# Attention's output of six heads kept in SBUF, with 4 KB of descriptor scratch in place of 16 KB

## The chip, the cores and the metric

The kernel runs on the 8 NeuronCores of one Trainium2 chip. Each core has a matmul engine (TensorE, "PE" in the profile, its weight loads "PEld"), VectorE ("DVE"), ScalarE ("ACT"), GpSimd ("POOL") and SyncE ("SP"), an on-chip memory SBUF of 128 partitions, and 16 DMA engines that move data between HBM and SBUF. Transfers are issued from SP, ACT and POOL; those of POOL use descriptors that POOL itself writes into a strip of SBUF, here called the descriptor scratch. The metric is the device time of the slowest core in microseconds, the median of several runs.

## The reference, cut to what matters

```python
xn = layernorm(x)                         # x: 4 sequences x 2048 tokens x 2048
# attention: 16 heads of 128
q, k, v = split(xn @ W_qkv.T)
q, k = rms_norm(rope(q)), rms_norm(rope(k))
att = softmax(causal(q @ k.T / sqrt(128))) @ v
# mixture of experts: 32 experts, 4 of them for each token, hidden 768
w4, e4 = top4(softmax(xn @ gate)); w4 = w4 / w4.sum()
g, u = split(xn @ gate_up[e])
moe = sum over e of w4[e] * ((u * silu(g)) @ down[e])
out = x + att @ W_o.T + moe
```

Weights arrive as float32; the matmuls are in bfloat16. Both the attention and the experts read the same `xn`.

## The kernel before, in words

**Split over cores.** Two cores share a sequence. Each has 1024 tokens of its own (`TOWN`) for queries, experts and output, and recomputes keys and values of all 2048. Every core reads the weights of all 32 experts.

**Stages.** First a layer norm of 16 blocks of 128 tokens, with the routing tables. Then a long middle in which expert steps and attention steps are woven together by `schedule()`: for each expert two blocks of 128 tokens, each with four gate-and-up pieces ("GU") and two down pieces ("DN"); between them, evenly, the attention steps of the heads, 0 to 15: "V", "Q", "S" (scores), "SF" (the last of a head). Then a tail: the output projection, 32 steps "W" (four groups of 512 columns `og`, eight token blocks `tb` each, `pe_w`, line 524), whose result VectorE adds to `resid` (`dve_w`, L1092), and 16 sums of the experts' results from `y4b` (`dve_sum`, L1102), the first of them after W step 11. ACT stores each finished half block (`out<-resid`).

**Weights of the experts.** 192 pieces of 3 MB in float32 land as 1.5 MB of bfloat16 in the five buffers `ring` (L1181, POOL's queue, with a cast on the way). A piece is loaded five pieces ahead, when the second block of an expert has been through the buffer. For each piece there is also an indirect load (L1186) into the same buffer, which finds its rows out of bounds and moves nothing, save where the second block belongs to another expert. The attention's weights go through the four buffers `wring`; those of the output projection also through seven buffers `wend`. POOL also gathers tokens (`xg`) and scatters results (`y_scr<-yb`).

**Attention's output.** For a head `h` and half `g`, `dve_sf` (L1062) multiplies the sum in PSUM by the reciprocal denominator and writes 128 x 512 bfloat16 to one of two small tiles `atst[g]`. SP stores it to HBM (`ao_scr<-atst`, L1299, 128 KB), 32 stores in all; VectorE waits for the store of the head before (`at_st[g]`) before it writes the tile again. After the last expert pieces have landed, SP reloads all of it (L1305) into `attn_out`, 4 MB, which lies where `vbuf`, `kf`, `qf` and other tiles of the attention were:

```python
last = NE * NPC - 3
sync.wait_ge(r_in[last % NR], 16 * (last // NR + 1))
sync.wait_ge(at_st[0], 16 * H)
sync.wait_ge(at_st[1], 16 * H)
sync.dma_start(out=attn_out..., in_=ao_d...).then_inc(ao_in, 16)
sync.dma_start(out=resid..., in_=x_d...).then_inc(res_in, 16)
```

`resid` (8 MB of x, L1307) follows on the same queue, and behind it the loads of `y4b` (2 MB each, L1319): three at first, and each further one when a sum has freed its buffer. The output projection's first step waits for `ao_in`; the first addition on VectorE waits for `res_in`. Four PSUM banks hold steps that VectorE has not added yet.

**SBUF.** All tiles have hand-made addresses from `SB_BASE` = 16512 up to `SB_TOP` = 229344; the 16 KB below are the descriptor scratch.

Of the kernel before, what the change touches and what calls it, by code (L numbers as in the profile page):

```python
# [7 lines left out]
BF16 = mybir.dt.bfloat16  # L8
# [6 lines left out]
P = 128  # L15
D = 2048
H = 16
HD = 128
TOWN = 1024
# [8 lines left out]
NPC = 6  # L28
PW = 6144
NR = 5  # L30
NW = 4
NX = 7
XBUF = [0, 1, 2, 3, 4, 5, 6, 0, 1, 2, 4, 5, 6, 0, 1, 2]
# [3 lines left out]
LN_EPS = 1e-5  # L37
RMS_EPS = 1.1920929e-07

SB_BASE = 16512  # L40
SB_TOP = 229344


# [119 lines left out]


def build_nc():
    nc = bass.Bass("TRN2", target_bir_lowering=False)

    x_d = nc.dram_tensor("x_tiles", [NTS, P, D], F32, kind="ExternalInput")
    watt_d = nc.dram_tensor("watt", [64, P, 2048], F32, kind="ExternalInput")
# [5 lines left out]
    mask_d = nc.dram_tensor("maskm", [2, P, P], BF16, kind="ExternalInput")  # L175
    constb_d = nc.dram_tensor("constb", [4, P, P], BF16, kind="ExternalInput")
    fconst_d = nc.dram_tensor("fconst", [P, 8], F32, kind="ExternalInput")
    ao_d = nc.dram_tensor("ao_scr", [H, P, TOWN], BF16)
    xn_d = nc.dram_tensor("xn_scr", [TOWN, D], BF16)
    y4_d = [nc.dram_tensor(f"y4_scr{i}", [4 * TOWN, D // 2], F32) for i in range(2)]  # L180
    out_d = nc.dram_tensor("out", [NT, P, D], F32, kind="ExternalOutput")
# [1 line left out]
    def at(name, shape, dtype, off):  # L183
        esz = {BF16: 2, F32: 4, U32: 4, I32: 4}[dtype]
        nbytes = int(np.prod(shape[1:])) * esz
        assert SB_BASE + off + nbytes <= SB_TOP, (name, off, nbytes)
        return nc.alloc_sbuf_tensor_at(name, shape, dtype, offset=SB_BASE + off)

    xnT = at("xnT", [P, KD * TSEQ], BF16, 0)
    resid = at("resid", [P, NT * D], F32, 0)  # L190
    RING = 65536
    ring = [at(f"ring{i}", [P, PW], BF16, RING + i * 12288) for i in range(NR)]
    WR = RING + NR * 12288
    wring = [at(f"wring{i}", [P, 2048], BF16, WR + i * 4096) for i in range(NW)]
    AT = WR + NW * 4096
    vbuf = at("vbuf", [P, NTS * 256], BF16, AT)
# [6 lines left out]
    rbln = at("rbln", [P, 512], F32, AT + 22528)  # L203
    rstd = at("rstd", [P, 512], BF16, AT + 24576)
    rope = at("rope_sb", [P, 2 * TSEQ], BF16, AT + 25600)
    attn_out = at("attn_out", [P, H * TOWN], BF16, AT)
    C0 = AT + 33792
    atst = [at(f"atst{i}", [P, 512], BF16, C0 + i * 1024) for i in range(2)]
    M0 = C0 + 2048
# [15 lines left out]
    C1 = M0 + 28160  # L225
# [9 lines left out]
    routec = at("routec_sb", [P, 192], BF16, C1 + 3712)  # L235
    w4 = at("w4", [P, 32], F32, C1 + 4096)
    gateb = at("gateb", [P, KD * 32], BF16, C1 + 4352)
    RT = AT + 8192
    r_w = at("r_w", [P, 256], F32, RT)
    r_eq = at("r_eq", [P, 256], F32, RT + 1024)  # L240
    r_c = at("r_c", [P, 256], F32, RT + 2048)
    r_oh = [at(f"r_oh{j}", [P, 256], F32, RT + 3072 + 1024 * j) for j in range(4)]
    r_m = at("r_m", [P, 256], BF16, RT + 7168)
    r_mc = at("r_mc", [P, 288], BF16, RT + 7680)
    r_mx = at("r_mx", [P, 8], F32, RT + 8256)
# [25 lines left out]
    PA = [ES.enter_context(nc.psum_tensor(f"PA{i}", [P, 512], F32)) for i in range(4)]  # L271
# [28 lines left out]

    w_in = [sem(f"w_in{i}") for i in range(NW)]
    qk_ev = sem("qk_ev")
# [8 lines left out]
    at_st = [sem("at_st0"), sem("at_st1")]  # L311
    ao_in = sem("ao_in")
    res_in = sem("res_in")

    r_in = [sem(f"r_in{i}") for i in range(NR)]
    rx_in = [sem(f"rx_in{i}") for i in range(NR)]
    xg_in = sem("xg_in")
# [7 lines left out]

    def xcols(k, c0, n):
        return xnT[:, k * TSEQ + c0: k * TSEQ + c0 + n]

    def x_half(half, i):
        return xnT[:].rearrange("p (k t) -> p k t", t=TSEQ)[:, 8 * half:8 * half + 8, i * P:(i + 1) * P]  # L330
# [18 lines left out]
    def before(of, i):  # L349
        return max((j for j in range(i) if of(j) == of(i)), default=None)  # L350
# [15 lines left out]
    def w_count(w):  # L366
        return 16 * (w // NW + 1)

    def wo_buffer(j):
        if j % 11 < 4:
            return wring[j % 11], w_in[j % 11], w_count(48 + j % 11 + 4 * (j // 11))
        return wend[j % 11 - 4], we_in[j % 11 - 4], 16 * (j // 11 + 1)
# [13 lines left out]
    def a_read(engine, *key):  # L388
        bank, n = AU[key]
        engine.wait_ge(a_free[bank], n + 1)  # L390
# [18 lines left out]
    def pe_logits(tensor, tb):  # L409
        if tb == 0:  # L410
            tensor.wait_ge(gate_in, 16)
        pe_x_ready(tensor, tb)
        for k in range(KD):
            mm = tensor.matmul(out=PA[3][:, tb * 32:(tb + 1) * 32], lhsT=xcols(k, tb * P, P),
                               rhs=gateb[:, k * 32:(k + 1) * 32],
                               start=(k == 0), stop=(k == KD - 1))
        if tb == NT - 1:
            mm.then_inc(rt_pe, 1)
# [17 lines left out]
    def pe_v(tensor, p, tt):  # L436
        bank, n = AU["V", p, tt]
        w0 = w_piece("V", p, 0)
        if tt == 0:
            for w in (w0, w0 + 1):  # L440
                tensor.wait_ge(w_in[w % NW], w_count(w))
        if n:
            tensor.wait_ge(a_free[bank], n)
        for s in range(2):
            for k in range(KD):
                mm = tensor.matmul(out=PA[bank][:, s * 256:(s + 1) * 256],  # L446
                                   lhsT=xcols(k, (2 * tt + s) * P, P),
                                   rhs=wring[(w0 + k // 8) % NW][:, (k % 8) * 256:(k % 8 + 1) * 256],
                                   start=(k == 0), stop=(k == KD - 1))
        mm.then_inc(a_full[bank], 1)  # L450
# [64 lines left out]
    def pe_w(tensor, og, tb):  # L515
        if (og, tb) == (0, 0):
            tensor.wait_ge(ao_in, 16)
        bank, n = AU["W", og, tb]
        tensor.wait_ge(a_free[bank], n)
        for c in range(H):  # L520
            buf, landed, count = wo_buffer(4 * og + c // 4)
            if tb == 0 and c % 4 == 0:
                tensor.wait_ge(landed, count)
            mm = tensor.matmul(out=PA[bank][:], lhsT=attn_out[:, c * TOWN + tb * P: c * TOWN + (tb + 1) * P],  # L524
                               rhs=buf[:, (c % 4) * 512:(c % 4 + 1) * 512],
                               start=(c == 0), stop=(c == H - 1))
        mm.then_inc(a_full[bank], 1)
# [12 lines left out]
    def pe_piece_in(tensor, b, i):  # L540
        n = NPC * (b // 2) + i
        if b % 2:
            tensor.wait_ge(rx_in[n % NR], 16 * (n // NR + 1))
        else:
            tensor.wait_ge(r_in[n % NR], 16 * (n // NR + 1))
        return ring[n % NR]
# [510 lines left out]
    def dve_sf(vector, h, g):  # L1057
        bank, n = AU["AV", h, g]
        vector.wait_ge(den_rb, 2 * h + g + 1)
        if h >= 1:  # L1060
            vector.wait_ge(at_st[g], 16 * h)
        vector.tensor_tensor(out=atst[g][:], in0=PA[bank][:], in1=rstd[:],  # L1062
                             op=ALU.mult).then_inc(a_free[bank], 1)

    def dve_gate(vector, b, i, q):
# [41 lines left out]
    def run_vector(vector):  # L1107
# [13 lines left out]
        for kind, u, v in SCHED[LEAD:]:  # L1121
            if late is not None:
                if late[0] == "GU":
                    dve_hidden(vector, late[1], late[2], q - 1)
                elif late[0] == "QS":
                    dve_norm(vector, late[1], 5)
                else:
                    dve_sf(vector, late[1], late[2])
                late = None
# [158 lines left out]
    def run_sync(sync):  # L1288
        sync.dma_start(out=fconst[:], in_=fconst_d[:]).then_inc(c_fc, 16)
        sync.dma_start(out=identb[:], in_=constb_d[0]).then_inc(c_id, 16)  # L1290
        for i in range(NTS):
            prev = before(lambda j: XBUF[j], i)
            if prev is not None:
                sync.wait_ge(ln_out, prev + 1)
            sync.dma_start(out=xstage[XBUF[i]][:], in_=x_d[i]).then_inc(x_in[XBUF[i]], 16)
        for h in range(H):
            for g in range(2):
                a_read(sync, "AV", h, g)
                sync.dma_start(out=ao_d[h][:, g * 512:(g + 1) * 512], in_=atst[g][:]).then_inc(at_st[g], 16)  # L1299

        last = NE * NPC - 3
        sync.wait_ge(r_in[last % NR], 16 * (last // NR + 1))
        sync.wait_ge(at_st[0], 16 * H)
        sync.wait_ge(at_st[1], 16 * H)
        sync.dma_start(out=attn_out[:].rearrange("p (h t) -> p h t", t=TOWN),  # L1305
                       in_=ao_d[:].rearrange("h p t -> p h t")).then_inc(ao_in, 16)
        sync.dma_start(out=resid[:].rearrange("p (tb d) -> p tb d", d=D),  # L1307
                       in_=x_d[:].rearrange("tb p d -> p tb d")[:, 0:NT, :]).then_inc(res_in, 16)

        bank, n = MU["DN", NB - 1, 3]  # L1310
        sync.wait_ge(m_full[bank], n + 1)
        sync.wait_ge(y_sc[0], 16 * NB)
        for s in range(2 * NT):
            half, tb = s // NT, s % NT
            if s == 2:
                sync.wait_ge(y_sc[1], 16 * NB)
            if s >= 3:
                sync.wait_ge(cmb_dve, s - 2)
            sync.dma_start(out=y4b[s % 3][:],  # L1319
                           in_=y4_d[half][:].rearrange("(n p j) f -> n p (j f)", p=P, j=4)[tb]  # L1320
                           ).then_inc(y4_in[s % 3], 16)
# [109 lines left out]
```

## Time and profile before

| | |
|---|---|
| Median of 3 runs | 2511.45 us (2508.58 to 2512.48) |
| Span of the profiled execution, slowest core (0) | 2493.4 us |
| Spans of the eight cores | 2451.2 to 2493.4 us |
| Median less span | 18.0 us |
| PE busy | 2093.6 us, 84% |
| DVE, ACT, POOL busy | 940.8, 992.8, 543.6 us |
| Share of the chain that ended last: PE, DMA | 58%, 23% |

The profile records one execution. A span runs from the first to the last instruction of a core; no separate total of the profiled execution is recorded, so what lies around the span is the difference to the median, 18.0 us. The page gives the busy share of every engine in 40 slices, the granted TensorE clock ("PEclk", in tenths), and the mean busy share of the 16 DMA engines. A DMA share near 1 says that the packets of all queues together fill the engines' time. "Waits" says which engine stood idle until which other work ended.

### The profile page before, as it was taken

How to read it: one execution, taken by the hardware profiler on the slowest of the kernel's cores; microseconds unless marked ns; L12 is line 12 of the kernel's file. 1: busy time of each engine (PE TensorE's matmuls, PEld its weight loads, DVE VectorE, ACT ScalarE, POOL GpSimd, SP SyncE). 2: the span in 40 equal slices, each digit the busy share in tenths (PEclk: the TensorE clock that was granted, in tenths of full speed). 3: DMA queues.
4: the chain of work that ended last, by engine and by line, in shares of the span. 5: the costliest groups of instructions: out<-in, count | busy, mean ns of one | idle time of the engine just before them, and what ended most of it. 6: DMA issues, size and time to landing. Idle time of an engine off the chain costs nothing.

```text
span 2493.4 us, 39760 instructions; the slowest of 8 cores (2451.2 to 2493.4 us)
## 1 busy us (share of the span) xinstructions
PE 2093.6 (84%) x12721; PEld 1203.9 (48%) x12899; DVE 940.8 (38%) x2005; ACT 992.8 (40%) x1967; POOL 543.6 (22%) x645
## 2 busy tenths in 40 slices
PE   3479789988898989888898989897988899887691
PEld 3345445644464547444654456444644464443240
DVE  6723342344324432434242423342243324342177
ACT  5833444354425442445344433443353424452000
POOL 0022222222222222222222222222122222222000
PEclk9689999999999999999999999999999999998796
DMA  9989999999999999999999999999989999999999
GB/s 281 197 151 179 172 176 174 178 174 178 178 182 170 180 171 182 167 181 175 183 160 179 179 184 174 165 179 184 177 163 184 169 179 177 183 177 228 266 263 336
DMA packets 109847, 469.78 MB, mean 188 GB/s; under 512 B 49872, under 2 KB 54096, under 8 KB 79952
## 3 DMA queue, kind: packets, MB, share of 16 engines
q0 software_dynamic: 92304, 386.20, 88.0%
q1 hardware_dynamic: 12608, 67.15, 8.4%
q10 hardware_dynamic: 4736, 13.88, 1.4%
q8 instruction: 113, 1.85, 0.3%
q14 instruction: 86, 0.70, 0.1%
HBM read 1373.13 MB, written 83.89 MB: 584 GB/s over the span
## 4 chain that ended last, share of the span: by engine, by line
PE 58%; DMA 23%; DVE 6%; ACT 4%; issue 4%; DVEq 2%; another core or an unknown queue 2%; ACTq 1%; SPq 0%; POOLq 0%
PE PM L556 20%; DMA ring<-wall 17%; PE PA L478 11%; PE PM L578 11%; PE PA L446 8%; DMA y4b<-y_scr 3%; DMA xstage<-x_tiles 2%; DVE resid L1102 2%; PE PM L535 1%; PE PA L511 1%; PE PA L496 1%; PE PA L498 1%; PE PA L524 1%; ACT sl L689 1%
## 5 line engine op out<-in xcount | busy, mean ns | idle before, releaser
L556 PE MATMUL PM<-ring,xT 128*128 128x384 bf16 x4096 | 723.9, 332 | 63.7 <-DMA ring<-wall 51.4
L556 PEld LDWEIGHTS PM<-ring,xT 128*128 128x128 bf16 x4096 | 401.9, 99 | 341.3 <-issue 87.0
L578 PE MATMUL PM<-ring,hT 128*128 128x512 bf16 x1466 | 381.8, 412 | 75.7 <-DVE hT L1164 31.3
L1186 POOL DMA_INDIRECT ring<-wall,widx x192 | 196.5, 1023 | 777.0 <-PE PM L556 414.4
L478 PE MATMUL PA<-xnT,wring 128*128 128x512 bf16 x1506 | 343.8, 379 | 2.1 <-ACT q_sb L658 0.3
L687 ACT ACTIVATE sl<-gs 128x192 f32<-128x192 f32 x256 | 92.9, 363 | 584.5 <-DVE gs L1068 584.5
L578 PEld LDWEIGHTS PM<-ring,hT 128*128 128x128 bf16 x1536 | 156.2, 104 | 264.2 <-issue 126.8
L1068 DVE TENSOR_SCALAR gs<-PM 128x192 f32<-128x192 f32 x256 | 91.2, 356 | 431.7 <-PE PM L556 430.2
L1075 DVE TENSOR_TENSOR gs<-gs,sl 128x192 f32<-128x192 f32 x256 | 91.6, 358 | 419.2 <-ACT sl L691 419.2
L1181 POOL DMA_DIRECT2D ring<-wall x190 | 107.3, 565 | 624.0 <-PE PM L578 292.9
L446 PE MATMUL PA<-wring,xnT 128*128 128x256 bf16 x2048 | 237.7, 275 | 4.1 <-DMA wring<-watt 4.1
L478 PEld LDWEIGHTS PA<-xnT,wring 128*128 128x128 bf16 x1536 | 150.3, 98 | 178.2 <-issue 1.5
L446 PEld LDWEIGHTS PA<-wring,xnT 128*128 128x128 bf16 x2048 | 201.7, 99 | 37.2 <-issue 5.1
L669 ACT ACTIVATE attnT<-PA 128x512 bf16<-128x512 f32 (+3 forms) x384 | 165.2, 481 | 116.4 <-PE PA L511 116.2
L1085 DVE COPY yb<-PM 128x512 f32<-128x512 f32 x128 | 88.4, 690 | 282.6 <-PE PM L578 279.8
L496 PE MATMUL PA<-attnT,vbuf 128*128 128x512 bf16 (+3 forms) x360 | 113.3, 328 | 44.9 <-DVE attnT L1054 30.2
L1203 POOL DMA_INDIRECT y_scr<-yb,tabS x128 | 135.1, 1055 | 73.0 <-issue 50.3
L498 PE MATMUL PA<-attnT,onesb2d 128*128 128x512 bf16 (+2 forms) x383 | 122.3, 332 | 5.4 <-ACT attnT L669 2.5
L698 ACT COPY yb<-PM 128x512 f32<-128x512 f32 x128 | 75.0, 586 | 123.3 <-PE PM L578 123.1
L689 ACT ACTIVATE sl<-sl,fconst_sb 128x192 f32<-128x192 f32 x256 | 116.3, 454 | 18.5 <-issue 1.0
L1021 DVE TENSOR_TENSOR qa<-q_sb,rope_sb 128x512 f32<-128x512 bf16 x96 | 66.4, 692 | 123.2 <-ACT q_sb L658 123.2
L511 PE MATMUL PA<-qf,kf 128*128 128x512 bf16 (+3 forms) x375 | 94.4, 332 | 15.6 <-DVE kf L1037 14.7
(145 smaller groups left out, 1933.3 us busy)
## 6 DMA issues: line engine op xcount, KB each, us to landing
ring<-wall POOLq DMA_DIRECT2D x190, 1536.0 KB, 19.8
y4b<-y_scr SPq DMA_DIRECT2D x16, 2048.0 KB, 18.4
wring<-watt POOLq DMA_DIRECT2D x56, 512.0 KB, 12.9
xstage<-x_tiles SPq DMA_DIRECT2D x16, 1024.0 KB, 26.2
resid<-x_tiles SPq DMA_DIRECT2D x1, 8192.0 KB, 56.8
out<-resid ACTq DMA_DIRECT2D x16, 512.0 KB, 18.8
xn_scr<-xn_tmp ACTq DMA_DIRECT2D x8, 512.0 KB, 21.5
ao_scr<-atst SPq DMA_DIRECT2D x32, 128.0 KB, 12.2
```

The costliest lines, as they stand in the source:

```text
L446: mm = tensor.matmul(out=PA[bank][:, s * 256:(s + 1) * 256], lhsT=xcols(k, (2 * tt + s) * P, P), rhs=wring[(w0 + k // 8) % NW][:, (k % 8) ...
L478: mm = tensor.matmul(out=PA[bank][:], lhsT=wring[w % NW][:, k * HD:(k + 1) * HD], rhs=xcols(k, tg * 512, 512), start=(k == 0), stop=(k == ...
L496: tensor.matmul(out=PA[ab][:, c0:512], lhsT=vbuf[:, kt * 256 + (h % 2) * P: kt * 256 + (h % 2 + 1) * P], rhs=attnT[t % 4][:, c0:512], star ...
L498: tensor.matmul(out=PA[db][:, c0:512], lhsT=onesb2d[:], rhs=attnT[t % 4][:, c0:512], start=first, stop=last, skip_group_check=True).then_i ...
L511: tensor.matmul(out=PA[bank][:, c0:512], lhsT=kf[:, kt * P:(kt + 1) * P], rhs=qf[:, g * 512 + c0:(g + 1) * 512], start=True, stop=True, sk ...
L556: mm = tensor.matmul(out=PM[bank][:, 0:384], lhsT=xT[b % 2][:, k * P:(k + 1) * P], rhs=buf[:, k * 384:(k + 1) * 384], start=(k == 0), stop ...
L578: mm = tensor.matmul(out=PM[bank][:], lhsT=hT[:, j * P:(j + 1) * P], rhs=buf[:, j * 1024 + c * 512: j * 1024 + (c + 1) * 512], start=(j == ...
L669: scalar.activation(out=attnT[t % 4][:, c0:512], in_=PA[bank][:, c0:512], func=AF.Exp).then_inc(a_free[bank], 1)
L689: scalar.activation(out=s[:], in_=s[:], func=AF.Ln, bias=fconst[:, 4:5])
L1181: gpsimd.dma_start(out=ring[n % NR][:], in_=wall_d[n * P:(n + 1) * P, :]).then_inc(r_in[n % NR], 16)
L1186: gpsimd.indirect_dma_start(out=ring[n % NR][:], out_offset=None, in_=wall_d[:], in_offset=bass.IndirectOffsetOnAxis(ap=widx[:, i * 33 + e ...
L1203: gpsimd.indirect_dma_start(out=y4_d[i][:], out_offset=bass.IndirectOffsetOnAxis(ap=tabS[:, NB + b:NB + b + 1], axis=0), in_=yb[i][:], in_ ...
```

## The change

The descriptor scratch is 4096 bytes per partition in place of 16384, and every tile moves down by 12288 bytes. The room at the top takes a new tile `attn_kept`, 6 heads x 1024 tokens. `dve_sf` writes heads 0 to 5 straight into it; heads 6 to 15 take the old way through `atst`, HBM and `attn_out`, which now holds ten heads. The 12 stores of the six heads and their part of the reload are gone; VectorE's wait for a store is gone for them and for head 6. `pe_w` reads each head from the tile that holds it. The order of instructions on every engine is the same otherwise, and nothing else is moved.

```diff
+KEEP = 6
...
-SB_BASE = 16512
+SCRATCH = 4096
+SB_BASE = SCRATCH + 128
...
-    nc = bass.Bass("TRN2", target_bir_lowering=False)
+    nc = bass.Bass("TRN2", target_bir_lowering=False, dynamic_dma_scratch_size=SCRATCH)
...
-    ao_d = nc.dram_tensor("ao_scr", [H, P, TOWN], BF16)
+    ao_d = nc.dram_tensor("ao_scr", [H - KEEP, P, TOWN], BF16)
...
-    attn_out = at("attn_out", [P, H * TOWN], BF16, AT)
+    attn_out = at("attn_out", [P, (H - KEEP) * TOWN], BF16, AT)
...
+    attn_kept = at("attn_kept", [P, KEEP * TOWN], BF16, C1 + 5376)
...
+    def attn_cols(h, c0, n):
+        held, row = (attn_kept, h) if h < KEEP else (attn_out, h - KEEP)
+        return held[:, row * TOWN + c0: row * TOWN + c0 + n]
...
-            mm = tensor.matmul(out=PA[bank][:], lhsT=attn_out[:, c * TOWN + tb * P: c * TOWN + (tb + 1) * P],
+            mm = tensor.matmul(out=PA[bank][:], lhsT=attn_cols(c, tb * P, P),
...
-        if h >= 1:
-            vector.wait_ge(at_st[g], 16 * h)
-        vector.tensor_tensor(out=atst[g][:], in0=PA[bank][:], in1=rstd[:],
+        if h > KEEP:
+            vector.wait_ge(at_st[g], 16 * (h - KEEP))
+        out = attn_cols(h, g * 512, 512) if h < KEEP else atst[g][:]
+        vector.tensor_tensor(out=out, in0=PA[bank][:], in1=rstd[:],
                              op=ALU.mult).then_inc(a_free[bank], 1)
...
-        for h in range(H):
+        for h in range(KEEP, H):
             for g in range(2):
                 a_read(sync, "AV", h, g)
-                sync.dma_start(out=ao_d[h][:, g * 512:(g + 1) * 512], in_=atst[g][:]).then_inc(at_st[g], 16)
+                sync.dma_start(out=ao_d[h - KEEP][:, g * 512:(g + 1) * 512], in_=atst[g][:]).then_inc(at_st[g], 16)
...
-        sync.wait_ge(at_st[0], 16 * H)
-        sync.wait_ge(at_st[1], 16 * H)
+        sync.wait_ge(at_st[0], 16 * (H - KEEP))
+        sync.wait_ge(at_st[1], 16 * (H - KEEP))
```

## Rows read from the trace of the kernel before

**Rows 1.** The page's first line, and its strip of DMA share in 40 slices.
```profile
span 2493.4 us, 39760 instructions; the slowest of 8 cores (2451.2 to 2493.4 us)
...
DMA  9989999999999999999999999999989999999999
```

**Rows 2.** Windows of the middle: busy us by engine, granted clock, DMA share, GB/s.
```profile
200.00:600.00 400.00, 353.50 (x2130) 200.96 (x2161) 143.96 (x321) 169.98 (x348) 99.65 (x116) 0.97 1.01 177
340.00:350.00 10.00, 9.95 (x59) 5.11 (x59) 6.60 (x11) 6.10 (x11) 2.11 (x3) 1.00 0.71 114
350.00:460.00 110.00, 98.84 (x672) 63.03 (x677) 34.11 (x86) 45.92 (x98) 28.02 (x32) 0.98 1.02 180
600.00:1000.00 400.00, 362.25 (x2293) 215.85 (x2322) 136.06 (x309) 166.97 (x343) 99.49 (x116) 0.98 1.00 176
```

**Rows 3.** PE's waits from 200 to 1000 us: total us, times, longest.
```profile
PE PM L556 <- DMA ring<-wall: 20.7, 12, 3.1
...
PE PM L578 <- DMA ring<-wall: 8.4, 2, 4.9
```

**Rows 4.** DMA from 200 to 1000 us: queues (packets, MB, share), then two issues.
```profile
q0 software_dynamic: 33460, 138.81, 99.2%
q1 hardware_dynamic: 1728, 1.57, 0.6%
...
ring<-wall POOLq DMA_DIRECT2D x71, 1536.0 KB, 20.2
...
ao_scr<-atst SPq DMA_DIRECT2D x12, 128.0 KB, 12.6
```

**Rows 5.** The chain that ended last, its tail: start us, us, what.
```profile
2298.68 39.67 another core or an unknown queue
...
2338.57 0.70 DVE resid L1092
...
2397.84 21.67 DMA y4b<-y_scr
...
2472.38 12.34 DMA y4b<-y_scr
```

**Rows 6.** Waits from 2281 to 2494 us.
```profile
DVE resid L1092 <- DMA resid<-x_tiles: 39.9, 1, 39.9
...
PE PA L524 <- DVE resid L1092: 25.0, 3, 23.5
...
PE PA L524 <- DMA attn_out<-ao_scr: 2.4, 1, 2.4
```

**Rows 7.** DMA issues from 2281 to 2338 us: KB, us from issue to landing.
```profile
resid<-x_tiles SPq DMA_DIRECT2D x1, 8192.0 KB, 56.8
...
attn_out<-ao_scr SPq DMA_DIRECT2D x1, 4096.0 KB, 18.8
wend<-watt POOLq DMA_DIRECT2D x7, 512.0 KB, 34.5
```

**Rows 8.** DMA queues from 2281 to 2300 us.
```profile
q1 hardware_dynamic: 2146, 4.87, 80.4%
```

**Rows 9.** DMA queues from 2300 to 2338 us.
```profile
q1 hardware_dynamic: 984, 8.16, 64.9%
```

**Rows 10.** Windows of the tail, columns as in rows 2.
```profile
2371.00:2380.00 9.00, 8.95 (x42) 4.10 (x42) 8.05 (x8) 0.00 (x0) 0.00 (x0) 1.00 0.71 141
2380.00:2484.00 104.00, 59.18 (x269) 26.47 (x272) 82.64 (x73) 0.00 (x0) 0.54 (x1) 0.81 1.00 330
```

**Rows 11.** POOL's queue in the whole span: packets, MB, share.
```profile
q0 software_dynamic: 92304, 386.20, 88.0%
```

**Rows 12.** Groups on POOL: count, busy us and mean ns, idle before by releaser.
```profile
L1186 POOL DMA_INDIRECT ring<-wall,widx x192 | 196.5, 1023 | 777.0 <-PE PM L556 414.4 <-PE PM L578 332.5 <-issue 17.1
...
L1223 POOL DMA_DIRECT2D gateb<-gate x1 | 0.7, 662 | 1.1 <-POOLq L166 1.1
```

**Rows 13.** POOL's direct issues into ring: duration ns min/median/max, first and last start.
```profile
L1181 POOL DMA_DIRECT2D ring<-wall x190: 527/567/603, 72.6 to 2245.0; - x190
```

## The prediction

> **What bounds the kernel now.** I read the page's strips first, then windows and waits of the middle, then the chain and the windows of the tail.
>
> In the middle, up to about 2200 us, the DMA share stands at 9 tenths or more in every slice [rows 1]. The windows say it more finely: over 400 us from 200 and over 400 us from 600 the share is 1.01 and 1.00, while PE is busy for 353.5 and 362.3 of 400 us [rows 2]. In one window of 10 us (340 to 350) the share falls to 0.71 with PE busy throughout; right behind it, for 110 us, it is 1.02 with PE at 98.8 of 110 us. So the DMA engines set the pace, with short stretches such as this one in which PE is behind and the DMA engines run out of requests. That fits PE's waits: from 200 to 1000 us it stood 14 times for a piece of `ring`, 29.1 us in all [rows 3]. By bytes this queue is nearly everything: in those 800 us POOL's queue fills 99.2% of the DMA engines' time and SP's queue 0.6% [rows 4].
>
> In the tail the chain that ended last shows one gap of 39.67 us, which it names an unknown queue, and which ends at VectorE's first addition into `resid` at 2338.57 [rows 5]. The waits give it its name: VectorE stood 39.9 us for `resid<-x_tiles`, and PE 23.5 us of its 25.0 for that addition, with its four banks full [rows 6]. `resid` was issued right behind the reload of `attn_out` on the same queue, at 2281.5, and took 56.8 us to land; `attn_out` took 18.8 [rows 7]. PE waited only 2.4 us for `attn_out` itself [rows 6]. Then the projection runs at PE's pace, and from about 2380 the chain is loads of `y4b`, with a DMA share of 1.00 over 104 us [rows 5, 10].
>
> **The change, part by part.**
>
> *Twelve stores less, heads 0 to 5.* They are exactly what SP's queue did from 200 to 1000 us: 12 issues, 1.57 MB, 1728 packets, 0.6% of the engines' time in 800 us [rows 4], that is 4.8 us of all 16 engines. (12 x 144 is 1728: 128 rows and 16 short packets each.) If the DMA engines were the bound throughout, all 4.8 us would come off. They are not in the short stretches where PE is behind, and a store that falls after the last wait of PE for a piece before such a stretch frees time that nobody uses. PE had 14 such waits, 29.1 us [rows 3], so there is room to take 4.8 us. I take three quarters, 3.6 us; the bounds are 0 (PE's own work or VectorE and ACT between its steps hide it) and 4.8.
>
> *The price of a small store.* By the rows a store is worth 4.8 / 12 = 0.4 us of all engines, though it takes 12.6 us to land. The Trainium skill (DMA: Bandwidth & Descriptors, Anatomy of one DMA — SWDGE (gpsimd) path) puts a DMA at about 2.0 us fixed plus its bytes over 436 GB/s, worked out for GpSimd's path. As an estimate by that page a store of 128 KB would be 2.3 us and twelve 27.6 us; but the same section calls the fixed part completion latency, and the share of 0.6% in this trace agrees with that: it is no engine time.
>
> *The reload is 2.5 MB and not 4.* From 2281 to 2300 us SP's queue held 80.4% of the engines for 19 us, 15.3 us of engine time for 4.87 MB, or 3.1 us per MB [rows 8]. The six heads are 1.57 MB: 4.9 us. `resid` begins to flow that much earlier. Behind 2300 us it has company: seven loads of `wend` were issued then [rows 7], and SP's queue gets 64.9% of 38 us, 24.7 us of engine time [rows 9]. Ahead of 2300 it gets 80% or more. So the 4.9 us of head start do 3.9 to 4.9 us of the 24.7, and these would have taken 3.9 / 0.649 = 6.0 to 4.9 / 0.649 = 7.6 us. `resid` should land 6 to 7.6 us earlier, I take 6.8.
>
> *What of that reaches the end.* What is late next after `resid`? PE's banks have been full for 23.5 us [rows 6], so it can resume at once. `attn_out` lands before PE has finished the last expert piece; its 2.4 us go, but they are within the wait for `resid`. The weights of the later steps were issued at a fixed point and are used much later than `resid`. So additions, projection and first sums all move by about 6.8 us. Then the loads of `y4b` fill the DMA engines for 104 us [rows 10], and that work is as large as before. Engine time is conserved: only 4.9 us of it has gone, and to gain more the tail must use idle time. The one pocket is 2371 to 2380 with a share of 0.71 [rows 10], 2.6 us. I take 6.0 us for the tail; the bounds are 4.0 and 7.5.
>
> *The waits for stores on VectorE* are gone for heads 1 to 6; the view of waits shows none for them, since a store has a whole head's time. I cost them at nothing. The product goes to another address with the same shape: nothing.
>
> *The smaller descriptor scratch.* POOL's queue moved 92304 packets [rows 11] for 641 DMAs (the counts of the groups on POOL, of which the first and last are shown [rows 12]): 144 each, nine per DMA engine, whatever the row's length. The buffers allow at most 12 of them in flight in the middle (five of `ring`, four of `wring`, `xg`, two of `yb`) and fewer than 20 in the tail, so 108 to 180 packets per DMA engine. I cost it at nothing: no instruction of POOL that issues a piece took over 603 ns, and POOL is otherwise waiting for PE, 777.0 us ahead of one group alone [rows 12, 13]. The bounds are 0 and the price of rival E below.
>
> The Trainium skill (DMA: Bandwidth & Descriptors, The descriptor swizzle) gives nine read and nine write descriptors per engine for a transfer of 128 partitions, and the same page 16 bytes for one. As an estimate from these figures 4096 bytes hold 256 descriptors, 28 such DMAs. The nine packets per engine and DMA in this trace agree. Another page of the Trainium skill (Debugging Trainium Hangs, 4. Descriptor Overflow) warns that too many descriptors for this strip, at 16 KB, hang the kernel; it speaks against a cut to a quarter, and no run here shows such a case.
>
> *Sum.* 3.6 + 6.0 = 9.6 us off. Durations come from an execution with a span of 2493.4 us [rows 1], which would become 2483.8; with the 18.0 us between that span and the median of the runs, 2511.45, the median becomes 2501.8, rounded 2502.
>
> **The rivals.**
>
> *A. Both terms hold* (the forecast): 7 to 13 us off, 2498.5 to 2504.5.
>
> *B. Only the tail pays.* PE is busy 88 to 91% of the middle, and its waits for DMA, 29.1 us in 800, are only part of its idle time. If it is PE with the chains of VectorE and ACT that sets the pace, freed DMA time leaves longer dips and nothing else: 4.5 to 7 us off, about 2505.5. For it: the chain gives PE 58% and DMA 23%. Against it: a share of 1.00 to 1.02 outside the dips.
>
> *C. The tail's gain is given back.* `resid` is earlier, but the sums come into a stretch that is full of loads anyway, and the projection's weights, still loading beside them, come late. Then the tail gives 1 to 2 us, and with part of the middle 0 to 4.5 us come off: about 2509. Against it: 4.9 us of engine time are really gone from a stretch with a share near 1.
>
> *D. More than both.* The freed time falls just before PE's waits, and dips grow shorter too: 13 to 18 us off, about 2496.
>
> *E. Slower: POOL must wait for room in the scratch.* Place: POOL, at the issue of a load or scatter. Whatever the strip holds, a quarter of it turns over four times as often in 92304 packets [rows 11], and it holds a quarter of the packets in flight. It decides once the DMAs in flight, up to 12 with 108 packets per engine, no longer fit: then a piece is issued only when an older transfer has landed, up to 20.2 us after its own issue [rows 4], and the engines have less queued than the one or two pieces that now cover each other. A piece takes about 11 us of the engines (71 pieces in 800 us [rows 4]); if each of the 190 direct loads [rows 13] came 1 us late with nothing queued behind, the price would be 190 us, and if one in four did, 48 us: 2550 us. Against it: no sign of a full strip today, since the longest of 190 issues took 603 ns [rows 13], but a strip four times as large could show none.
>
> By the Trainium skill's figures above (28 DMAs of nine descriptors, against 12 in flight) the strip would not fill, and E would cost nothing; the warning on overflow is the page's reason for it.
>
> **How the numbers follow.** A 0.50, B 0.22, C 0.15, D 0.06, E 0.07. The predicted time is A's, 2502. A measurement of this kernel tells a change of about 0.2%, 5.0 us, from none, so faster means below 2506.4: A, D and two thirds of B, 0.71. Within 0.2%: the rest of B and C, 0.22. Slower: E, 0.07. The range reaches from the middle of D to the far side of C, and leaves E out: 2495 to 2510.
>
> **What would show each step.** The profile after should have 20 stores, no `ao_scr` issue before about 1000 us, and 2560 KB in the reload. The reload lands in about 12 to 13 us in place of 18.8, VectorE's wait for `resid` is some 35 us or less in place of 39.9, and the time from the reload's issue to the first addition falls from 57 us to about 50. From 200 to about 990 us the same expert pieces should be through, with a DMA share still at 1.00; if the share falls to 0.99 and the pieces are no earlier, it is B. If the time from the first addition to the end grows by over 3 us, it is C. POOL's issues should keep their 567 and 1023 ns; if any grows to several us, or PE's waits for `ring` from 200 to 1000 us rise well above 29.1 us, it is E, and the forecast is wrong in sign.

## The result, and the profile after

| | before | after |
|---|---|---|
| Median of 6 runs each | 2510.86 us | 2500.94 us |
| Ratio, with its 95% interval | | 0.9959 (0.9948 to 0.9969) |
| Second comparison, e4 (13 runs after, 35 before) | 2493.42 us | 2483.98 us |
| Ratio there | | 0.9970 (0.9959 to 0.9981) |

The change takes off 10 us of 2511, 0.41%; forecast were 9.6 us. The ratios leave out runs that fell in a slower state of the chip, such as the one of 2651 us among the six after.

One caution comes first. The six executions after whose cores were recorded ended 1.5 to 1.6 us behind the span of their slowest core (2500.57 us for a span of 2499.0). The profiled execution of before had a span of 2493.4 [rows 1], so it must itself have taken about 2495 us, below every one of the six runs of before (2506.09 at least). Of the 18.0 us that the prediction took for time around the span, about 16 were the difference between that execution and the timed ones. So the two spans can't be compared (the profile after has the longer one), and what follows compares stretches within a trace, or ratios.

The middle after: two windows and the DMA queues from 200 to 1000 us (columns as in [rows 2] and [rows 4]).

```profile
200.00:600.00 400.00, 354.28 (x2127) 201.03 (x2157) 143.98 (x320) 168.82 (x346) 99.56 (x116) 0.97 1.01 177
600.00:1000.00 400.00, 359.66 (x2270) 214.52 (x2302) 134.48 (x306) 166.67 (x341) 99.14 (x115) 0.97 1.00 174
```

```profile
q0 software_dynamic: 33053, 139.62, 100.0%
...
ring<-wall POOLq DMA_DIRECT2D x70, 1536.0 KB
```

SP's queue, 0.6% before [rows 4], has no row any more: the 12 stores are gone, and the DMA share is still 1.00. POOL's queue has taken the time. PE's waits for `ring` in the same stretch:

```profile
PE PM L563 <- DMA ring<-wall: 24.1, 11, 5.4
PE PM L585 <- DMA ring<-wall: 10.6, 4, 3.7
```

They are 34.7 us where [rows 3] had 29.1. Neither this nor the 70 pieces against 71 says that the middle became slower: one execution against another on these sums is not fine enough, as the doubled stores below show.

The tail after. First the stores and the reload (duration ns of the issue, first and last start), then the DMA issues from 2292 to 2349 us, which answer to [rows 7].

```profile
L1307 SPq DMA_DIRECT2D ao_scr<-atst x20: 319/320/331, 1069.6 to 2280.5; - x20
L1313 SPq DMA_DIRECT2D attn_out<-ao_scr x1: 375/375/375, 2292.7 to 2292.7; - x1
```

```profile
resid<-x_tiles SPq DMA_DIRECT2D x1, 8192.0 KB, 48.0
...
attn_out<-ao_scr SPq DMA_DIRECT2D x1, 2560.0 KB, 13.7
```

20 stores, the first at 1069.6, and 2560 KB that land in 13.7 us in place of 18.8 (12 to 13 were expected); `resid` lands 48.0 us after its issue in place of 56.8. The waits from 2292 to 2499 us answer to [rows 6]:

```profile
DVE resid L1100 <- DMA resid<-x_tiles: 30.9, 1, 30.9
PE PA L531 <- DVE resid L1100: 25.6, 5, 18.8
```

39.9 us have become 30.9, and PE's longest wait for a free bank 18.8 in place of 23.5. Last the windows that answer to [rows 10], at the same distance from the first addition (2341.4 us here); the second of them ends, as before, some 9 us before the end of the core:

```profile
2374.00:2383.00 9.00, 8.95 (x42) 4.09 (x42) 8.41 (x8) 0.00 (x0) 0.00 (x0) 1.00 1.03 148
2383.00:2490.00 107.00, 60.76 (x267) 26.55 (x270) 81.95 (x73) 0.00 (x0) 0.54 (x1) 0.81 1.00 334
```

The pocket of idle DMA time, 0.71 before, is filled (1.03), and the stretch of full engines behind it is 107 us in place of 104. The mean over the eight cores says the same: from the first addition to the end the DMA engines stood idle for 8.5, 8.5 and 7.9 us in the three traces with a full reload (before, e1, e3), and for 6.3, 6.5 and 6.5 us in those with ten heads (after, e4, e2). These are the stretches times one less their DMA share; a share is given to a hundredth, 1.6 us here. So about 2 us of idle time were used, less than the 2.6 us of the pocket, and some 6 us stayed idle.

Since each core has such a tail, the stretches can be averaged over the eight cores of a trace, each taken from the core's own rows (issue of the reload on SP, first addition into `resid` on DVE, end of the core):

| us, mean of 8 cores | reload to first addition | first addition to end | reload to end |
|---|---|---|---|
| before | 58.5 | 154.1 | 212.5 |
| after | 50.0 | 158.1 | 208.2 |
| after, second profile (e4) | 48.7 | 157.5 | 206.2 |
| scratch alone (e1) | 58.4 | 154.7 | 213.1 |
| stores kept, reload of ten heads (e2) | 49.5 | 158.1 | 207.6 |
| stores gone, full reload (e3) | 57.4 | 154.3 | 211.8 |

With the reload of ten heads the first addition comes 8.7 us earlier (58.1, the mean of the three full reloads, less 49.4, the mean of the three others); 3.5 us of that are given back behind it (157.9 less 154.4), and 5.2 us stay (212.5 less 207.3). The traces of e1 to e4 alone, all from one chip, give 5.5 us. These sums too vary from chip to chip or execution to execution: the two traces with a full reload from other chips have 217.0 (e6) and 215.9 us (e9) from reload to end.

POOL's direct issues into `ring`, as in [rows 13]:

```profile
L1189 POOL DMA_DIRECT2D ring<-wall x190: 530/567/597, 72.9 to 2254.2; - x190
```

The smaller scratch changed nothing here.

### The profile page after: what moved, and what is told of

The parts are those of the page before. It is cut to its first block, busy times and chain, and to the rows that moved or that the text cites. A ratio compares the mean times of both kernels' runs of the same rounds, so it can differ in the third digit from the quotient of the medians.

```text
span 2499.0 us, 39724 instructions; the slowest of 8 cores (2462.0 to 2499.0 us)
## 1 busy us (share of the span) xinstructions
PE 2097.9 (84%) x12721; PEld 1205.0 (48%) x12899; DVE 940.9 (38%) x2005; ACT 993.4 (40%) x1967; POOL 545.6 (22%) x645
## 4 chain that ended last, share of the span: by engine, by line
PE 55%; DMA 26%; DVE 7%; ACT 5%; issue 4%; DVEq 2%; ACTq 1%; POOL 0%; SPq 0%; POOLq 0%
PE PM L563 19%; DMA ring<-wall 19%; PE PA L485 11%; PE PM L585 10%; PE PA L453 8%; DMA y4b<-y_scr 3%; DMA resid<-x_tiles 2%; DMA xstage<-x_tiles 2%; DVE resid L1110 2%; PE PM L542 1%; PE PA L531 1%; ACT sl L696 1%; PE PA L518 1%; PE PA L503 1%; PE PA L505 1%
## 5 line engine op out<-in xcount | busy, mean ns | idle before, releaser
L1194 POOL DMA_INDIRECT ring<-wall,widx x192 | 196.7, 1024 | 787.3 <-PE PM L563 399.2
L518 PE MATMUL PA<-qf,kf 128*128 128x512 bf16 (+3 forms) x375 | 94.4, 332 | 14.4 <-DVE kf L1044 13.5
```

Of the source, the lines that this page charges most:

```text
L518: tensor.matmul(out=PA[bank][:, c0:512], lhsT=kf[:, kt * P:(kt + 1) * P], rhs=qf[:, g * 512 + c0:(g + 1) * 512], start=True, stop=True, sk ...
L1194: gpsimd.indirect_dma_start(out=ring[n % NR][:], out_offset=None, in_=wall_d[:], in_offset=bass.IndirectOffsetOnAxis(ap=widx[:, i * 33 + e ...
```

## The experiments

All were timed in five rounds beside the kernel before on the same chip; e1 to e4 shared one set of its runs (median 2493.42 us), e5 to e8 another (2523.87 us), e9 to e12 a third (2520.23 us). Beside some ratios stands a second, rougher reading: the difference between the medians of the runs that the ratio counts.

**e1, the scratch alone.**

```diff
-SB_BASE = 16512
+SCRATCH = 4096
+SB_BASE = SCRATCH + 128
...
+    nc = bass.Bass("TRN2", target_bir_lowering=False, dynamic_dma_scratch_size=SCRATCH)
```

> The kernel before with the 4 KB scratch alone: all tiles 12288 bytes lower, the space at the top left empty, every store and the full reload kept. Theory (the two DMA terms make the whole gain, the scratch costs nothing): ratio to before 1.000, within 0.2%. Rival E (POOL waits for room in the scratch): above 1.003, with POOL's issues longer than their 567 and 1023 ns. A third possibility, that the lower addresses or the smaller scratch themselves are worth the gain: ratio near 0.996.

Ratio 1.0002 (0.9991 to 1.0012), and POOL's direct issues into `ring` last 527/567/595 ns as before. The scratch and the lower addresses cost and bring nothing beyond about 0.1%; the gain comes from the attention's output.

**e2, the tail's part alone.**

```diff
-        for h in range(KEEP, H):
+        for h in range(H):
...
+                src = attn_cols(h, g * 512, 512) if h < KEEP else atst[g][:]
+                sync.dma_start(out=ao_d[h][:, g * 512:(g + 1) * 512], in_=src).then_inc(at_st[g], 16)
...
-                       in_=ao_d[:].rearrange("h p t -> p h t")).then_inc(ao_in, 16)
+                       in_=ao_d[:].rearrange("h p t -> p h t")[:, KEEP:H, :]).then_inc(ao_in, 16)
```

> The changed kernel, but heads 0 to 5 are stored to HBM as before (12 stores, never reloaded); the reload stays at ten heads. Theory: only the term of the tail is left, about 6 us off (bounds 4 to 7.5), ratio 0.9976 (0.997 to 0.9984). Rival B (only the tail pays): the whole measured gain of 0.41% is here, ratio 0.996. Rival C (the tail's gain is given back): ratio 0.999 to 1.000, and the time from the first addition to the end 3 us or more longer than the 155 us of before.

Ratio 0.9992 (0.9970 to 1.0013). The interval holds the theory's value, rival C's, and 1.000 too. Rival B's 0.996, the whole gain in the tail, lies outside; but on this chip the whole gain measured 0.9970 (e4), and that lies on the interval's edge, so the run decides nothing. Its trace shows the tail 5.5 us shorter than that of e1 (207.6 and 213.1 in the table above).

**e3, the middle's part alone.**

```diff
+    attn_pad = at("attn_pad", [P, KEEP * TOWN], BF16, AT + (H - KEEP) * TOWN * 2)
...
+        sync.dma_start(out=attn_pad[:].rearrange("p (h t) -> p h t", t=TOWN),
+                       in_=xn_d[0:KEEP * P, 0:TOWN].rearrange("(h p) t -> p h t", p=P)).then_inc(pad_in, 16)
         sync.dma_start(out=attn_out[:].rearrange("p (h t) -> p h t", t=TOWN),
```

> The changed kernel, but the reload is as large as before: ahead of the ten heads six rows of 2 KB per partition are read from another scratch tensor into the place of the six heads and not used. Theory: only the term of the middle is left, about 3.6 us off (bounds 0 to 4.8), ratio 0.9986 (0.998 to 1.000); VectorE's wait for resid is back at about 40 us. Rival B: ratio 1.000. If the middle were worth more than its engine time (dips shortened), below 0.998.

Ratio 0.9994 (0.9968 to 1.0021), again too wide to tell theory from rival B. VectorE's wait for `resid` is back at 37.2 us, where about 40 were expected.

**e4, the changed kernel again.** No edit.

> The changed kernel once more, for a second profile and a ratio on the same chip as its two halves. Theory: ratio 0.996, and the two halves add up to it: their gains of 2.4 and 1.4 thousandths together 3.8. From the reload's issue to the first addition 48 to 50 us, from there to the end 155 to 158 us. A rival: the gain varies between chips by as much as it is large, then 0.998 or 0.994.

Ratio 0.9970 (0.9959 to 0.9981): the change is confirmed, a thousandth smaller than at first, with intervals that meet. The two halves sum to 1.4 thousandths where the whole is 3.0; with intervals of 2 thousandths or more to each side that is no contradiction. The medians give 3.3 us for e2 and 4.4 us for e3, 7.7 together, and 9.3 us for the whole. Halves this small called for larger doses.

**e5, all 16 heads.**

```diff
+        held, row = attn_kept, h % KEEP
...
-            tensor.wait_ge(ao_in, 16)
+            a_read(tensor, "AV", H - 1, 1)
...
-        for h in range(KEEP, H):
-            for g in range(2):
-                a_read(sync, "AV", h, g)
-                sync.dma_start(out=ao_d[h - KEEP]...
+        a_read(sync, "AV", H - 1, 1)
...
-        sync.dma_start(out=attn_out...
```

> All 16 heads stay on chip in time: the 32 stores and the whole reload are gone. There is room for six, so head h is written over head h minus 6, and the projection reads the wrong heads; the work of every compute engine is as before. Theory: 16/6 of the change, if both terms are proportional: 16/6 x 9.6 = 26 us off, ratio 0.990. By the measured ratios of the change (0.9959 and 0.997) between 0.989 and 0.992. Rival B (only the tail pays): 16/6 x 6 = 16 us, ratio 0.9936. Rival C (gain given back in the tail): above 0.996. The reload is gone, so resid should land some 35 us after its issue.

Ratio 0.9866 (0.9804 to 0.9929): 34 us off, 18 to 49. This kernel computes a wrong output, since the projection reads wrong heads; its times alone are of use, and the same holds for e9 and e10. The gain grows with the dose, as the theory has it and rival C has not. The point is above the theory's 26 us (by the medians 29.0 us). One thing in it is not in proportion: `resid` no longer waits for the last store to land. In the trace of before SP stood 12.0 us for that store; what this is worth was not separated here. So although rival B's 0.9936 lies just outside the interval, the run does not exclude B: its 16 us and those 12 us together would lie within. The two runs e9 and e10 keep the wait.

**e6, the stores doubled.**

```diff
                 sync.dma_start(out=ao_d[h][:, g * 512:(g + 1) * 512], in_=atst[g][:]).then_inc(at_st[g], 16)
+                if h < H - 1:
+                    sync.dma_start(out=ao2_d[h][:, g * 512:(g + 1) * 512], in_=atst[g][:]).then_inc(at_st[g], 16)
```

> The kernel before with 30 more stores of 128 KB in the middle: each store of heads 0 to 14 is made twice, the second to another scratch tensor; the reload is as before. Theory (the DMA engines set the pace of the middle): 30 x 0.3 to 0.4 us = 9 to 12 us slower, ratio 1.0036 to 1.0048. Rival B (PE and its partners set the pace): 1.000 to 1.001.

Ratio 1.0059 (1.0033 to 1.0084), 14.9 us slower, 0.50 us for each of 30 stores (0.28 to 0.71). Theory expected 9 to 12 us, and the interval holds that; the medians differ by 19.2 us. Rival B (1.000 to 1.001) is out: the interval starts at 1.0033. Nor do the added stores act by a wait of VectorE for a store: the view of waits shows none here either. The DMA queue of SP and the pieces from 200 to 1000 us:

```profile
q1 hardware_dynamic: 3456, 3.15, 1.2%
...
ring<-wall POOLq DMA_DIRECT2D x69, 1536.0 KB, 21.9
ao_scr<-atst SPq DMA_DIRECT2D x24, 128.0 KB, 12.9
```

24 stores there are 1.2% of 800 us, 9.6 us, so 0.4 us each, as [rows 4] had it; 69 pieces get through. PE's waits:

```profile
PE PM L557 <- DMA ring<-wall: 30.7, 13, 4.4
PE PM L579 <- DMA ring<-wall: 8.2, 2, 4.6
```

38.9 us with twice the stores, 29.1 with one [rows 3], 34.7 with none: the direction is not kept, so this sum can't weigh 12 stores from one execution each. The ratio weighs the 30, with one reserve: in this trace the tail from reload to end is 217.0 us on the mean of 8 cores, 4.5 us longer than in before, though the last added store is issued at 2209.1 us, ahead of the reload at 2325.5. No trace of before from this chip is there to compare. If the kernel before has them on this chip too, the price stands; if not, 0.15 of the 0.50 us for a store arose in the tail and not in the middle.

**e7, a scratch of 1 KB.** The changed kernel, all addresses kept.

```diff
-SCRATCH = 4096
-SB_BASE = SCRATCH + 128
+SCRATCH = 1024
+SB_BASE = 4096 + 128
```

> The changed kernel at the same addresses with a scratch of 1024 bytes, a quarter of the changed kernel's. Theory (nine descriptors for each DMA and engine): a quarter again of the DMAs fit, fewer than the buffers allow in flight, so POOL may now have to wait at times: ratio to before between 0.997 and 1.02, and if it waits, some of its issues last several us. If a DMA needed many more descriptors than nine, far worse, above 1.05. If the scratch does not limit what is in flight at all: ratio as the changed kernel, 0.996 to 0.997.

Ratio 0.9950 (0.9927 to 0.9973): as the changed kernel. But POOL does something new. Its waits that nothing in the profile releases, ahead of the direct loads into `ring`, in the kernel before and then in e7 (total us, times, longest):

```profile
POOL ring L1181 <- issue: 9.3, 7, 7.0
```

```profile
POOL ring L1189 <- issue: 81.6, 28, 6.4
```

28 waits and 81.6 us in place of 7 and 9.3. Over the eight cores there are 26 to 38 such waits and 73.6 to 106.2 us, in before 5 to 11 waits and 8.3 to 13.2 us. This fits POOL waiting for room in a scratch that is now small. The durations of the issues show nothing of it (528/567/596 ns), where the expectation, and the prediction for rival E, looked for issues of several us: the wait stands ahead of the issue, as idle time. With 4 KB the same row of the changed kernel is:

```profile
POOL ring L1189 <- issue: 4.3, 9, 1.0
```

So what looks like rival E's mechanism shows at a quarter of the size, and even there it does not move the end measurably: the waits are 2.9 us on average, and the DMA share from 200 to 1000 us is still 1.00, so other transfers were queued meanwhile.

**e8 and e12, seven heads with 2 KB.**

```diff
-KEEP = 6
+KEEP = 7
...
-SCRATCH = 4096
+SCRATCH = 2048
```

> The changed kernel with a scratch of 2 KB and the 2 KB won given to a seventh head. Theory: one more head is worth 9.6 / 6 = 1.6 us, or by the measured ratios 1.2 to 1.7 us: ratio to before 0.9954 to 0.9965, not to be told from the changed kernel in one comparison. Rival: 2 KB is too little for what is in flight and the ratio is above 0.999.

> The kernel with seven heads kept and 2 KB of scratch once more, beside the split one on the same chip. Theory: ratio 0.9956 as in its first comparison, between 0.995 and 0.9965.

Ratios 0.9956 (0.9928 to 0.9983) and 0.9964 (0.9947 to 0.9982): as good as the changed kernel, and not to be told from it. This version beats before in both comparisons; whether the seventh head adds anything stays open at this precision.

**e9, the middle alone, 30 stores less.**

```diff
+        for g in range(2):
+            a_read(sync, "AV", H - 1, g)
+            sync.dma_start(out=ao_d[H - 1][:, g * 512:(g + 1) * 512], in_=attn_cols(H - 1, g * 512, 512)).then_inc(at_st[g], 16)
...
+        for j in range(2):
+            sync.dma_start(out=attn_pad[:].rearrange("p (h t) -> p h t", t=TOWN)[:, 8 * j:8 * j + 8, :],
+                           in_=xn_d[:, j * TOWN:(j + 1) * TOWN].rearrange("(h p) t -> p h t", p=P)).then_inc(pad_in[j], 16)
```

> The middle alone with a larger dose: of the 32 stores only the two of head 15 are made, all heads go to attn_kept (head h over head h minus 6), and a reload as large as before (32 KB per partition, in two transfers from another scratch tensor, unused) is made at the same point, after the stores of head 15 have landed. The projection reads the wrong heads. Theory: 30 stores less; at 0.3 to 0.4 us each 9 to 12 us off, by the price of the doubled stores (0.5 us) 15 us: ratio 0.994 to 0.9965. Rival B (the middle pays nothing): 1.000. The time from the reload's issue to the end stays at 211 to 213 us.

Ratio 0.9943 (0.9922 to 0.9964): 14.4 us off, 0.48 us for each store (0.30 to 0.66). Rival B is out from this side too. SP's queue has no row from 200 to 1000 us, and POOL's has 99.7%. That e6 and e9 give nearly the same price is partly luck: by the medians e9 takes off 10.4 us, 0.35 us for each store, and e6 costs 0.64. One expectation missed: from the reload's issue to the end the trace has 215.9 us on the mean of 8 cores, not 211 to 213. The traced execution was the slowest of the seven (2518.34 us, median 2509.67); why its tail is longer stays open, and if it is so in the other six, the missing stores are worth more than the ratio shows.

**e10, the tail alone, the reload gone.**

```diff
+        for h in range(H):
+            for g in range(2):
+                a_read(sync, "AV", h, g)
+                sync.dma_start(out=ao_d[h][:, g * 512:(g + 1) * 512], in_=attn_cols(h, g * 512, 512)).then_inc(at_st[g], 16)
...
+        sync.wait_ge(at_st[0], 16 * H)
+        sync.wait_ge(at_st[1], 16 * H)
         sync.dma_start(out=resid[:].rearrange("p (tb d) -> p tb d", d=D),
```

> The tail alone with a larger dose: all 32 stores are made as before, and the whole reload of 4 MB is gone; resid is issued at the same point, after the stores of head 15 have landed. The projection reads the wrong heads (as above). Theory: 4.19 MB at 3.1 us per MB, 13 us of engine time, all of it off if the tail stays full of loads: ratio 0.9948 (0.9935 to 0.996). Rival C (given back behind the first addition): 0.998 or above. resid lands 36 to 40 us after its issue.

Ratio 0.9927 (0.9902 to 0.9953): 18.4 us off (11.8 to 24.7), by the medians 15.8, where 13 were expected. `resid`, its issue and the waits for it:

```profile
resid<-x_tiles SPq DMA_DIRECT2D x1, 8192.0 KB, 30.8
```

```profile
DVE resid L1100 <- DMA resid<-x_tiles: 12.0, 1, 12.0
...
PE PA L531 <- DMA wend<-watt: 12.7, 2, 7.5
```

`resid` lands 30.8 us after its issue, sooner than the 36 to 40 us expected (mean of 8 cores 31.4, against 57.8 in before), so the first addition is 27 us earlier. From that issue to the end of the core are 199.7 us on the mean of 8 cores, against 212.5 from the reload's issue in before: 12.8 us shorter, about the engine time of 4.19 MB (13 us at 3.1 us per MB). Against e9, whose trace is from the same chip and has a full reload, it is 16.2 us (215.9 less 199.7), so the agreement with 13 is known to some 3 us only. A good third to a half of the earlier start is given back, and now PE waits for `wend`, the weights of the later steps. Rival C, that all is given back, is out. Together e9 and e10 take off 32.8 us, e5 34; for the wait for the last store, which e5 drops besides, nothing is left that sizes with such intervals could show.

**e11, `resid` in eight transfers,** on the kernel with seven heads.

```diff
-        sync.dma_start(out=resid...
+        for tb in range(NT):
+            sync.dma_start(out=resid[:, tb * D:(tb + 1) * D], in_=x_d[tb]).then_inc(res_in[tb], 16)
...
-                if (u, v) == (0, 0):
-                    vector.wait_ge(res_in, 16)
+                if u == 0:
+                    vector.wait_ge(res_in[v], 16)
```

> The kernel with seven heads kept and 2 KB of scratch, and resid loaded in eight transfers of 1 MB, each with its own semaphore, so that the first addition waits for the first of them and not for all 8 MB. Theory (the tail is bound by the DMA engines' time, of which this saves none): the first addition is 15 us or more earlier, but the end only by what idle time the engines have, at most 3 us: ratio to before 0.9945 to 0.996, as the unsplit one or 1 us per thousand below. Rival (the wait for resid is itself the bound of the tail): 15 to 20 us more off, ratio 0.988 to 0.990.

Ratio 0.9977 (0.9961 to 0.9992), not below the unsplit kernel's 0.9964 on the same chip; the expected 0.9945 to 0.996 was missed on the slow side, and whether the split itself costs something stays open. The waits of its tail:

```profile
PE PA L531 <- DMA wend<-watt: 25.2, 3, 11.0
DVE resid L1110 <- DMA y4b<-y_scr: 23.9, 8, 6.2
...
DVE resid L1100 <- DMA resid<-x_tiles: 15.8, 3, 6.0
```

The first of them in the unsplit kernel (e12):

```profile
PE PA L531 <- DMA wend<-watt: 5.0, 1, 5.0
```

The first addition comes 21.5 us behind the issue of the reload and not 48.0 (means of 8 cores, e11 and e12), and the end is no earlier: 210.8 against 208.6 us from that issue. 26 us of head start on the wait that stands out most in the tail are worth nothing: PE now waits 25.2 us for `wend` in place of 5.0, while the waits for `y4b` are as before (23.9 and 22.7 us). That fits a tail whose bytes are the same and whose DMA engines are full. The rival (the wait for `resid` is the bound) is out.

## Why the prediction came out as it did, step by step

**What bounds the middle.** Right. A store more or less moves the end by 0.48 to 0.50 us (e6, e9; intervals 0.28 to 0.71 and 0.30 to 0.66), which agrees with the 0.4 us that it takes of all DMA engines, though PE is busy 88 to 91% of the time and waits for `ring` in 3.6% of it. The DMA share of 1.00 told this, the chain's 23% for DMA did not. One reading was too smooth: the strip in [rows 1] has two slices at 8 tenths ahead of 2200 us, not 9 or more in every one.

**The term of the middle, 3.6 us.** Right in kind, probably too small. Twelve stores at 0.48 us are 5.8 us (3.6 to 7.9 by e9's interval, 3.3 to 8.5 by e6's; 4.2 by e9's medians), so the 3.6 us stand at the lower edge. The deduction of a quarter, for stores that fall after PE's last wait before a dip, was a choice without a row, and nothing measured shows such a loss. The upper bound of 4.8 us lies within the intervals, below both points.

**The term of the tail, 6.0 us.** Right in size. By e10, 18.4 us for 4.19 MB, 6/16 of it is 6.9 us (4.4 to 9.3; 5.9 by the medians); by the traces of the tail 5.2 us stay. Its two parts were forecast as 6.8 us earlier and 0.8 given back; measured are 8.7 and 3.5. Both were too small, and their errors cancel; why `resid` lands that much sooner stays open. That is not all luck: the prediction bounded the sum by the engine time (4.9 us, and 2.6 us of idle time at most), and about 2 us of idle time were used. But the sign that it named for rival C, a stretch behind the first addition longer by over 3 us, came true at 3.5 us without C being right. That sign was drawn too tight; it is the sum of both parts that tells.

**The sum, 9.6 us.** Measured 10.3 us (7.8 to 13.1) and 7.5 us (4.7 to 10.2). The terms as the doses give them are 5.8 and 5.2 to 6.9 us, 11.0 to 12.7 together: above both points, within the first interval and above the second. By the medians they are 4.2 and 5.9, 10.1 us, where e4 has 9.3. The 9.6 us stand between the two measured values; that they do to a few tenths, with a middle term probably 1 to 2 us too small, is luck.

**The waits on VectorE and the address of the product, nothing.** Not tested by themselves. In e1 all addresses are 12288 bytes lower, at no cost, and even with twice the stores (e6) VectorE shows no wait for one.

**The scratch, nothing.** Right (e1). At 4 KB POOL's unexplained waits ahead of the direct loads into `ring` are 4.3 us, at 1 KB 81.6. The Trainium skill (DMA: Bandwidth & Descriptors) gives nine read and nine write descriptors per engine for a transfer to 128 partitions (The descriptor swizzle) and 16 bytes for one (Terms). As an estimate from these figures 1 KB holds 64 descriptors, seven such DMAs, and the waits at 1 KB agree with that. The warning of the Trainium skill (Debugging Trainium Hangs, 4. Descriptor Overflow) did not come true with these transfers: at 4, 2 and 1 KB every run ended.

**The time around the span, 18.0 us.** Wrong: it is 1.5 to 1.6 us, and the profiled execution of before was a short one. The predicted difference did not hang on it, the predicted level did only by starting from the median.

**The rivals.** B is out by e6 and e9, C by e10 and the tail of the traces (some 40% of the head start is given back, not all), E by e1, since the ratio there stays below 1.0012; e7 shows something like its mechanism, without the price. D, 13 us or more, is out by the second comparison (10.2 us at most); the first just touches it.

## What to carry to other kernels

Where the share of the DMA engines is 1.00 over long stretches, price every transfer by its engine time (packets' share times the window), not by its latency or by how long an engine is seen waiting for one: a 128 KB store that took 12.6 us to land was worth about 0.5 us. The longest wait in such a stretch is not a lever by itself; splitting the load that it waited for freed 26 us at one place and none at the end. And where an effect is smaller than the measurement, raise the dose (30 stores, the whole reload) before arguing over halves.

## What the runs showed that was not expected

A scratch of 1 KB, a sixteenth of the usual one, costs this kernel nothing measurable (0.9950 against before, with six heads kept), though POOL then stands still 28 times ahead of its direct loads. Two executions of one kernel can differ by 10 us and more (e9: 2503.47 to 2518.34 us), so a profile's level says little about a change of 10 us. And the kernel before had medians of 2493.42 to 2523.87 us in four comparisons, 1.2% apart, three times the effect studied here; only the runs beside each other tell it.
